# The first pair's x is read once, by channels, in duos of 1024 pixels of either half

## The chip, the cores and the metric

The kernel runs on one core of one Trainium2 chip. Its time is the device time of one execution in microseconds. The kernel before takes 2437.72 us, the median of three runs (2437.53, 2437.72 and 2442.13 us).

## The reference, cut to what matters

`x` has 8 images of 192 channels and 128 x 128 pixels, all in float32. It is normalised by groups (32 groups of 6 channels, one mean and one variance for each image and group), projected to 64 features, scanned by a GRU in four directions, projected back, averaged over the directions and added to `x`:

```python
def _scan_direction(x, Wi, bi, W_ih, W_hh, b_ih, b_hh, Wo, bo, transpose, reverse):
    b, c, h, w = x.shape
    xs = jnp.transpose(x, (0, 3, 2, 1)) if transpose else jnp.transpose(x, (0, 2, 3, 1))
    if reverse:
        xs = xs[:, :, ::-1, :]
    A, T = (xs.shape[1], xs.shape[2])
    seq = xs.reshape(b * A, T, c) @ Wi.T + bi
    hs = _gru_scan(seq, W_ih, W_hh, b_ih, b_hh)
    out = hs @ Wo.T + bo
    ...

def _gn(v, G=32, eps=1e-5):
    g = v.reshape(B_, G, C_ // G, H_, W_)
    m = jnp.mean(g, axis=(2, 3, 4), keepdims=True)
    s = jnp.var(g, axis=(2, 3, 4), keepdims=True)
    return ((g - m) / jnp.sqrt(s + eps)).reshape(v.shape)

x = x + (right + down + left + up) / 4.0      # each a _scan_direction(_gn(x), ...)
```

The projection of normalised x is a matmul with scaled weights: each row of `Wi.T` is multiplied by the channel's 1/std, and the means go into a bias. So the projection of an image can't begin before all of that image has been read once for its statistics.

## The kernel before, in words

Images go in four pairs, and a scan of 128 steps is run for each pair. The projected pair (`seq`, 64 KB a partition) stays in SBUF; image 0 of a pair has the upper 64 partitions of it and image 1 the lower 64. While pair g is scanned, the statistics and the projection of pair g+1 are woven between its steps. For the first pair there is nothing to weave them into: they stand alone before the first scan, and this stretch, the prologue, is what the change rewrites. The scans, the woven work and the ending stay as they are.

The prologue has two passes over the 25.2 MB of the pair.

- **Statistics.** SP loads each image flat, as 128 partitions of 96 KB (one and a half channels a partition), in 32 loads of 768 KB (rows of 6 KB) into four slots `x0[0..3]` of `work` (L506). The load into a slot waits until DVE has used it (`pro_used`). DVE takes 128 `bn_stats` of 384 elements (L1228) and two `bn_aggr` (L1135). Then a chain of small steps runs between PE, DVE and POOL: group means (L767), the variance about them, channel values (L771 to L774), the inverse root on POOL (L576), the scaled weights `wa`, `wb`, `wc` (L1180), the bias (L778 to L782, L1184).
- **Projection.** SP loads the pair again, by channels, as 32 tiles of 512 pixels (`load_x`): one load of 512 KB for channels 0 to 127 of both images over 128 partitions (L381, rows of 2 KB), and two of 128 KB for the upper 64 channels, of image 0 on partitions 0 to 63 and of image 1 on partitions 64 to 127 (L383). Nine slots of `work` hold tiles. PE takes six float32 matmuls of 256 columns a tile (L794, L797, L799), each two instructions. ACT adds the bias and writes `seq` (L684). The scan starts when all 32 tiles are written (`seq_written`).

The order on each engine is the order in which the code is written; engines meet at semaphores only. Every DMA of `x` is issued on SP's queue. ACT's queue issues the 44 small loads of weights first (L640), then writes, changes and reads back an identity in memory (L671 to L677); PE's first instruction waits for all 44 (`w_loaded`), and so does `weights_prepared` on DVE (L1041 to L1044), which stands after the statistics. POOL clears `hsum` (64 KB a partition, L570) at once. `hsum` sums the states in the scan, and nothing uses it in the prologue.

## Time and profile before

| | us |
|---|---|
| median of three runs | 2437.72 |
| slowest of the three | 2442.13 |
| span of the profiled execution, first to last instruction | 2441.8 |
| its own time, taken as the slowest run, 0.3 above the span | 2442.1 |
| first matmul of the first scan, from the span's start | 178.96 |

Columns of the views: the table by stage has the stretch, its length, the busy time (and number of instructions) of PE, PEld (weight loads of PE), DVE, ACT and POOL, the TensorE clock granted as a share of full speed, the mean busy share of the 16 DMA engines, and GB/s. The chain of waits runs back from the last instruction of the program to the first; a row has a start, a length and what was waited for. A row of the time line or of a queue's issues has a start, a length, the engine, the line and the operation. A DMA row in slices shows GB/s in 40 equal slices of its stretch; "us to landing" counts from the issue to the last byte. PE busy means that a matmul is under way; matmuls overlap, so it doesn't tell how many.

The span has four scans of some 550 us and two stretches without one: the prologue of 179 us at the front, and the last pair's way out at the end.

### The profile page before, as it was taken

The numbers are of one execution on the slowest core, as the hardware profiler recorded it, in microseconds if no ns is written. First come the engines' busy times: TensorE is split into PE (matmuls) and PEld (weight loads), VectorE is DVE, ScalarE is ACT, GpSimd is POOL, SyncE is SP. The second block draws the span as 40 slices with busy tenths as digits, with TensorE's granted clock in tenths as the row PEclk, the third lists the DMA queues.
The fourth block names the chain that finished last, engine by engine and source line by source line (L and its number), as shares of the span: only waits on it lengthen the run. The fifth ranks groups of instructions, "written<-read, shape, count | busy, mean of one in ns | idle before, by whom it ended". The sixth has DMA issues, their size and how long they took to land.

```text
span 2441.8 us, 81329 instructions
## 1 busy us (share of the span) xinstructions
PE 2153.7 (88%) x32176; PEld 1375.8 (56%) x32176; DVE 1997.7 (82%) x4912; ACT 1604.1 (66%) x3525; POOL 1537.6 (63%) x2119
## 2 busy tenths in 40 slices
PE   0579999899989999999989999999989999999983
PEld 0335555555556666556556666656656666666551
DVE  7309999877779999888879999888877878787883
ACT  0126666677767888677767888677767888887610
POOL 2007777667777777667777777667777777777710
PEclk9999999999999999999999999999999999999997
DMA  9993333255679999688989999689987666664379
GB/s 348 274 254 86 102 102 92 56 155 177 189 230 293 257 244 247 156 235 254 272 270 287 264 247 242 161 226 266 262 271 203 159 151 160 150 157 118 92 266 368
DMA packets 325721, 509.28 MB, mean 209 GB/s; under 512 B 24928, under 2 KB 140000, under 8 KB 325344
## 3 DMA queue, kind: packets, MB, share of 16 engines
q1 hardware_dynamic: 307296, 478.23, 70.3%
q10 hardware_dynamic: 18048, 25.85, 3.0%
q8 instruction: 257, 4.21, 0.7%
q14 instruction: 120, 0.98, 0.1%
HBM read 352.98 MB, written 151.01 MB: 206 GB/s over the span
## 4 chain that ended last, share of the span: by engine, by line
DVE 32%; PE 30%; ACT 17%; issue 7%; DMA 7%; POOL 4%; SPq 2%; ACTq 0%; DVEq 0%; POOLq 0%
PE bank L916 21%; DVE r L1059 10%; DVE r L1064 10%; ACT r L718 7%; ACT z L722 6%; DVE h L1078 6%; DMA work<-x 4%; DVE bank L1069 3%; PE bank L896 3%; ACT bank L726 2%; SPq L383 1%; POOL hsum L595 1%; POOL hsum L579 1%; DVE bn L1051 1%; PE bank L917 1%
## 5 line engine op out<-in xcount | busy, mean ns | idle before, releaser
L916 PE MATMUL bank<-h,wh 64*64 64x256 f32 x6144 | 1491.9, 385 | 119.4 <-DVE h L1078 97.4
L896 PE MATMUL bank<-seq,wx 64*64 64x256 f32 x6072 | 1519.8, 383 | 14.3 <-DVE r L1064 8.5
L898 PE MATMUL bank<-seq,wx 64*64 64x256 f32 x6072 | 1521.8, 383 | 0.7 <-issue 0.7
L917 PE MATMUL bank<-h,wh 64*64 64x256 f32 x6144 | 1493.6, 386 | 0.4 <-issue 0.4
L587 POOL TENSOR_TENSOR v<-z,h 128x256 f32<-128x256 f32 x1024 | 747.6, 731 | 596.2 <-ACT z L722 569.5
L916 PEld LDWEIGHTS bank<-h,wh 64*64 64x64 f32 x6144 | 711.4, 132 | 585.0 <-DVE h L1078 414.5
L896 PEld LDWEIGHTS bank<-seq,wx 64*64 64x64 f32 x6072 | 741.2, 132 | 189.3 <-DVE r L1064 106.0
L595 POOL TENSOR_TENSOR hsum<-hsum,h 128x256 f32<-128x256 f32 x1024 | 752.3, 735 | 127.5 <-DVE h L1078 101.4
L898 PEld LDWEIGHTS bank<-seq,wx 64*64 64x64 f32 x6072 | 739.4, 132 | 28.9
L917 PEld LDWEIGHTS bank<-h,wh 64*64 64x64 f32 x6144 | 700.8, 132 | 1.6 <-issue 1.2
L1059 DVE SCALAR_TENSOR_TENSOR r<-bank,bhh,r 128x256 f32<-128x256 f32 x1024 | 490.4, 479 | 254.5 <-ACT r L718 247.1
L722 ACT ACTIVATE z<-bank,brz 128x256 f32<-128x256 f32 x1024 | 486.2, 475 | 297.6 <-PE bank L917 279.7
L718 ACT ACTIVATE r<-bank,brz 128x256 f32<-128x256 f32 x1024 | 485.8, 474 | 144.5 <-PE bank L917 141.9
L726 ACT ACTIVATE bank<-r,bih 128x256 f32<-128x256 f32 x1024 | 486.0, 475 | 109.2 <-DVE r L1064 93.5
L1069 DVE SCALAR_TENSOR_TENSOR bank<-z,bank 128x256 f32<-128x256 f32 x1024 | 430.5, 420 | 75.2 <-ACT bank L726 73.1
L1078 DVE TENSOR_TENSOR h<-v,bank 128x256 f32<-128x256 f32 x1024 | 424.8, 415 | 32.2 <-POOL hsum L595 11.8
L1064 DVE TENSOR_TENSOR r<-bank,r 128x256 f32<-128x256 f32 x1024 | 430.6, 420 | 17.7
L864 PE MATMUL bank<-work,ident 64*64 64x256 f32 x888 | 239.0, 389 | 0.7 <-issue 0.7
L862 PE MATMUL bank<-work,ident 64*64 64x256 f32 x888 | 232.4, 382 | 0.0
L1051 DVE BATCH_NORM_STATS2 bn<-work 128x6 f32<-128x384 f32 x384 | 211.5, 551 | 0.0
L882 PE MATMUL bank<-work,wo_b 64*64 64x256 f32 x768 | 205.6, 386 | 0.0
L880 PE MATMUL bank<-work,wo_a 64*64 64x256 f32 x768 | 205.1, 385 | 0.0
(101 smaller groups left out, 2517.7 us busy)
## 6 DMA issues: line engine op xcount, KB each, us to landing
work<-x SPq DMA_DIRECT2D x384, 384.0 KB, 6.2
work<-x SPq DMA_DIRECT2D x144, 512.0 KB, 6.0
out<-work SPq DMA_DIRECT2D x192, 384.0 KB, 4.7
work<-x SPq DMA_DIRECT2D x288, 128.0 KB, 6.0
work<-x SPq DMA_DIRECT2D x32, 768.0 KB, 6.6
seq_next<-work SPq DMA_DIRECT2D x48, 512.0 KB, 6.2
work<-hsum_last SPq DMA_DIRECT2D x48, 512.0 KB, 6.7
seq<-x SPq DMA_DIRECT2D x16, 512.0 KB, 7.2
```

Of the source, the lines that this page charges most:

```text
L587: pool.tensor_tensor(v[:, c, :], z[:, c, :], h[:, c, (t + 1) % 2, :], ALU.mult).then_inc(v_ready[c], 1)
L595: pool.tensor_tensor(px, px, as_pair(h[:, c, t % 2, :], c), ALU.add).then_inc(h_added[c], 1)
L718: act.activation(r[:, c, :], rx_ps[c][:, 0:N2], ACT.Sigmoid, bias=brz[:, 0:1]).then_inc(r_ready[c], 1)
L722: act.activation(z[:, c, :], z_ps[c][:, 0:N2], ACT.Sigmoid, bias=brz[:, 1:2]).then_inc(z_ready[c], 1)
L726: act.activation(hn_ps[c][:, 0:N2], r[:, c, :], ACT.Tanh, bias=bih[:, 2:3]).then_inc(n_ready[c], 1)
L896: pe.matmul(as_pair(ps[LOW, :], c), wx[HIGH, gate, :], px[HIGH], start=start, stop=False, skip_group_check=True)
L898: return pe.matmul(as_pair(ps[HIGH, :], c), wx[LOW, gate, :], px[LOW], start=start, stop=False, skip_group_check=True)
L916: pe.matmul(ps[LOW, 0:N2], wh[LOW, gate, :], state[LOW], start=start, stop=True, skip_group_check=True)
L917: return pe.matmul(ps[HIGH, 0:N2], wh[HIGH, gate, :], state[HIGH], start=start, stop=True, skip_group_check=True)
L1059: dve.scalar_tensor_tensor(out=r[:, c, :], in0=hn_ps[c][:, 0:N2], scalar=bhh[:, 2:3], in1=r[:, c, :], op0=ALU.add, op1=ALU.mult).then_inc( ...
L1064: dve.tensor_tensor(r[:, c, :], rx_ps[c][:, N2:2 * N2], r[:, c, :], ALU.add).then_inc(t2_ready[c], 1)
L1078: dve.tensor_tensor(h[:, c, t % 2, :], v[:, c, :], hn_ps[c][:, N2:2 * N2], ALU.subtract)\
```

## The change

The first pair's x is read once, by channels, and stays in SBUF from the statistics to the projection.

- An image is split into 8 **duos**: 1024 pixels of its upper half and the 1024 at the same place of its lower half, all 192 channels, 1.57 MB. A duo is three loads: channels 0 to 127 of both halves over 128 partitions (1 MB, rows of 4 KB), and the upper 64 channels of the upper half on partitions 0 to 63 and of the lower half on partitions 64 to 127 (256 KB each).
- A duo lies in a **home** of 12 KB a partition: four in `work`, five in `hsum`. Image 0 and the first duo of image 1 fill the nine homes at once. The other seven duos of image 1 each wait until a duo of image 0 has been projected (`duo_projected`). `hsum` is therefore cleared later, in five pieces, as the homes in it are projected.
- The statistics are taken image by image from the duos, 6 `bn_stats` of 512 a duo. Group means are made with a matrix `same` (which channels share a group), which PE and DVE make in the prologue from the loaded selections; so `weights_prepared` is moved ahead, behind the first two duos of image 0.
- Order of the whole: load and count image 0, its chain, project it; load and count image 1, its chain, project it. The projection of a duo is 24 float32 matmuls of 64 x 64 on 256 columns in three phases of 8 (low channels straight, high channels, low channels crossed). Image 0 is written to `seq` by ACT in 4 pieces a duo; of image 1 ACT and DVE write two each.

```diff
-    PRO = SPART // XW
+    WHOMES = 4
+    HHOMES = 5
+    BLOCKS = TILES // 2
+    DUOS = BLOCKS // 2
+    DUO = 2 * TILE
+    first_home = [k if k < WHOMES - 1 else k + 1 for k in range(DUOS)]
+    second_home = [WHOMES - 1] + first_home[:DUOS - 1]
+    duo_order = (list(range(DUOS)), list(range(WHOMES, DUOS)) + list(range(1, WHOMES)) + [0])
+    FIRST_CLEARS = [(DUOS, 8 * XW, NB * HH * BW)] + [(DUOS + k + 1, 2 * k * XW, 2 * (k + 1) * XW) for k in range(4)]
+    SX_FREE_AT = DUOS + 4 + 2
...
# SP
                 elif pair == 1:
-                    sp.wait_ge(x0_used, 3 * WSLOTS + XPS)
+                    sp.wait_ge(duo_projected, SX_FREE_AT)
...
-            for j in range(PRO // 2):
-                for s in range(PSLOTS):
-                    if j > 0:
-                        sp.wait_ge(pro_used[s], j)
-                    ...
-            for i in range(TILES):
-                ...
-                load_x(x0[:, s], 0, i, x0_loaded[s])
+            for image in range(2):
+                for j in range(DUOS):
+                    s = duo_home[image][j]
+                    if image == 1 and j >= 1:
+                        sp.wait_ge(duo_projected, j)
+                    px = slice(j * DUO, (j + 1) * DUO)
+                    low = x_px[image, 0:CLOW, :].rearrange("c (k m) -> c k m", k=2)
+                    sp.dma_start(home[s][:, 0:2, :], low[:, :, px]).then_inc(block_loaded[s], 16)
+                    for k in range(2):
+                        at_px = k * (PX // 2) + j * DUO
+                        sp.dma_start(home[s][k * D:(k + 1) * D, 2, :], x_px[image, CLOW:C, at_px:at_px + DUO])\
+                          .then_inc(block_loaded[s], 16)
# POOL
-            for b in range(NB):
-                pool.memset(hsum[:, b], 0.0).then_inc(hsum_cleared, 1)
...
+            for after, lo, hi in FIRST_CLEARS:
+                pool.wait_ge(duo_projected, after)
+                pool.memset(hsum_flat[:, lo:hi], 0.0).then_inc(hsum_cleared, 1)
# PE
+            def make_same():
+                pe.wait_ge(w_ready, 5)
+                sel = (s_low[:, :], sel_both)
+                for k in range(2):
+                    for m in range(2):
+                        at_col = (2 * k + m) * P
+                        last = pe.matmul(same_ps[:, at_col:at_col + P], sel[k], sel[m], start=True, stop=True, ...)
+                last.then_inc(same_made, 1)
+            def first_phase(image, n, phase):
+                k = DUOS * image + n
+                ...
+                if phase == 0 and k >= 3:
+                    pe.wait_ge(seq_by_act, first_parts(ACT_PARTS, k - 2))
+                    ...
+                if phase == 2:
+                    pe.wait_ge(duo_crossing, k + 1)
+                for side in range(2):
+                    for a in range(2):
+                        for lower in range(2):
+                            out_lanes = HALVES[lower if a == 0 else 1 - lower]
+                            ...
+                            last = pe.matmul(blocked(ps, side), weights, half(px, side), ...)
+            def project_first(image):
+                pe.wait_ge(first_dve, NFD * image + 14)
+                first_phase(image, 0, 0)
+                first_phase(image, 0, 1)
+                for n in range(DUOS):
+                    if n + 1 < DUOS:
+                        first_phase(image, n + 1, 0)
+                    first_phase(image, n, 2)
+                    if n + 1 < DUOS:
+                        first_phase(image, n + 1, 1)
...
-            group_means(0)
-            channel_stats(0)
-            mean_bias(0)
-            pe.wait_ge(w_ready, 4)
-            project_first()
+            make_same()
+            for image in range(2):
+                first_group_means(image, 0, 0)
+                first_group_means(image, 1, 2)
+                first_mean_bias(image)
+                project_first(image)
# DVE
             def weights_prepared():
                 dve.wait_ge(w_loaded, 16 * N_WEIGHT_LOADS)
...
+                dve.tensor_tensor(sel_both, s_ha[:, :], s_hb[:, :], ALU.add).then_inc(w_ready, 1)
+                dve.wait_ge(same_made, 1)
+                for k, share in ((0, 2.0 / 3.0), (1, 1.0 / 3.0)):
+                    dve.tensor_scalar(first_rstd_w[:, 2 * k * P:2 * (k + 1) * P],
+                                      same_ps[:, 2 * k * P:2 * (k + 1) * P], share, None, ALU.mult)\
+                       .then_inc(same_ready, 1)
...
+            for j in range(2):
+                count_duo(0, j)
             weights_prepared()
+            for j in range(2, DUOS):
+                count_duo(0, j)
+            first_statistics(0)
+            for j in range(DUOS):
+                count_duo(1, j)
+            first_statistics(1)
+            project_first()
```

Three places in the instruction streams matter. The first is DVE's stream (VectorE). Before, at the end of the statistics pass, `w_loaded` is waited for behind all 128 `bn_stats` (`BN_STATS`; `bn` are its results, `work` the loaded x):

```order
L1228 BN_STATS bn<-work 128x6 [waits pro_loaded3]
L1228 BN_STATS bn<-work 128x6 x3
L1135 BN_AGGR mv<-bn 128x2 [waits pro_used2,pro_used3,pro_used1,pro_used0]
L1135 BN_AGGR mv<-bn 128x2
L1140 TENSOR_TENSOR sm<-mv,bank 128x2 [waits stat_pe,stat_dve]
L1144 TENSOR_TENSOR sm<-sm 128x2 [waits stat_dve]
L1148 TENSOR_TENSOR mv<-mv,sm 128x2 [waits stat_dve]
L1153 TENSOR_SCALAR sm<-bank 128x3 [waits stat_pe]
L1154 COPY sm<-bank 128x3
L1041 TENSOR_TENSOR brz<-bih,bhh 128x2 [waits w_loaded]
```

The wait came late there, as the tenth of these rows. Now it is the fifth row of DVE's whole program, and the two copies of `same` out of PSUM (`seq_first<-bank`) wait for PE as well:

```order
L1343 BN_STATS bn<-work 128x6 [waits block_loaded0]
L1343 BN_STATS bn<-work 128x6 x5
L1343 BN_STATS bn<-work 128x6 [waits block_loaded1]
L1343 BN_STATS bn<-work 128x6 x5
L1151 TENSOR_TENSOR brz<-bih,bhh 128x2 [waits w_loaded]
L1152 TENSOR_SCALAR wo_a<-wo_a 128x128
L1153 TENSOR_SCALAR wo_b<-wo_b 128x128
L1154 TENSOR_SCALAR wo_c<-wo_c 128x128
L1155 TENSOR_TENSOR seq_first<-s_ha,s_hb 128x128
L1158 TENSOR_SCALAR seq_first<-bank 128x256 [waits same_made]
L1158 TENSOR_SCALAR seq_first<-bank 128x256
L1343 BN_STATS bn<-work 128x6 [waits block_loaded2]
```

So 36 of image 0's 48 `bn_stats` moved behind the wait for the weights. The second place is SP's queue. Before, where the statistics pass ends and the projection's loads begin (`pro_used` is DVE's release of a slot):

```order
L506 DMA work<-x 128x1536 [waits pro_used2]
L506 DMA work<-x 128x1536 [waits pro_used3]
L381 DMA work<-x 128x2x512 [waits pro_used0]
L383 DMA work<-x 64x512 x2
L381 DMA work<-x 128x2x512 [waits pro_used1]
L383 DMA work<-x 64x512 x2
```

Now, from the last duo of image 0 to the third of image 1:

```order
L557 DMA hsum<-x 128x2x1024
L560 DMA hsum<-x 64x1024 x2
L557 DMA work<-x 128x2x1024
L560 DMA work<-x 64x1024 x2
L557 DMA work<-x 128x2x1024 [waits duo_projected]
L560 DMA work<-x 64x1024 x2
L557 DMA work<-x 128x2x1024 [waits duo_projected]
L560 DMA work<-x 64x1024 x2
```

The first 27 loads have no wait at all, and what releases the others is PE, where it was DVE that released the statistics' slots. The third place is PE's stream. Before, the last step of the chain and the first tile (`wc`, `wa`, `wb` are the scaled weights):

```order
L778 MATMUL bank<-sm,wi_high 128x1 [waits stat_dve]
L780 MATMUL bank<-sm,wi_low 64x1
L782 MATMUL bank<-sm,wi_low 64x1
L794 MATMUL bank<-work,wc 128x4x8x8 [waits x0_loaded0,stat_dve,w_ready]
L794 MATMUL bank<-work,wc 128x4x8x8
L797 MATMUL bank<-work,wa 64x4x8x8
L799 MATMUL bank<-work,wb 64x4x8x8
```

Now, the first two duos of image 0 (`seq_first` holds the scaled weights of the upper channels):

```order
L867 MATMUL bank<-sm,wi_high 64x1 x2
L893 MATMUL bank<-work,wa 64x4x8x8 [waits first_dve]
L893 MATMUL bank<-work,wa 64x4x8x8 x7
L893 MATMUL bank<-work,seq_first 64x4x8x8 x8
L893 MATMUL bank<-work,wa 64x4x8x8 x8
L893 MATMUL bank<-work,wa 64x4x8x8 [waits duo_crossing]
L893 MATMUL bank<-work,wa 64x4x8x8 x7
```

PE no longer waits for a load while it projects: what it projects has been counted, so it has landed.

## Rows read from the trace of the kernel before

**Rows 1.** busy time by stage, one stretch of the statistics, one of the projection
```profile
40.00:60.00 20.00, 0.00 (x0) 0.00 (x0) 18.49 (x41) 1.28 (x1) 0.00 (x0) 1.00 0.97 357
...
120.00:140.00 20.00, 13.50 (x75) 7.55 (x76) 0.00 (x0) 4.12 (x6) 0.00 (x0) 1.00 1.07 252
```

**Rows 2.** the chain that ended last, in order of time: start, length, what
```profile
18.43 1.95 DVE bn L1228 x4
...
76.59 3.65 DVE mv L1135 x2
...
162.05 13.93 DMA work<-x
...
178.22 0.70 ACT seq L684
178.96 0.43 PE bank L896
```

**Rows 3.** DMA, 40 slices of 441 to 453 us: three tiles of pair 1
```profile
GB/s 0 0 0 0 0 0 68 68 143 232 335 403 423 396 321 184 198 218 273 348 335 376 382 239 191 219 246 253 287 348 369 410 232 184 137 34 14 0 0 0
```

**Rows 4.** DMA, 40 slices of 1293 to 1305 us
```profile
GB/s 287 379 369 420 413 382 372 242 205 208 188 160 225 249 232 208 239 225 215 215 195 208 198 198 143 171 232 379 379 375 389 406 396 410 382 437 437 410 423 382
```

**Rows 5.** what SP issued around then: start, length
```profile
1289.43 1.26 SPq L465 DMA_DIRECT2D work<-x  x2
...
1293.60 0.38 SPq L420 DMA_DIRECT2D seq<-seq_next  x1
```

**Rows 6.** the last weight that ACT issued, and what it issued behind it
```profile
29.72 0.62 ACTq L640 DMA_DIRECT2D bhh<-b_hh  x1
30.38 0.61 ACTq L671 DMA_DIRECT2D ident_dram<-ident  x1
39.67 0.47 ACTq L674 DMA_DIRECT2D ident_dram<-ones  x1
```

**Rows 7.** landing of the 44 weight loads (L640)
```profile
DMA to landing us min/median/max: 6.3/7.2/9.7
```

**Rows 8.** SP's issues of tiles in the projection, 22 tiles apart
```profile
90.95 0.37 SPq L381 DMA_DIRECT2D work<-x  x1
...
159.93 0.59 SPq L381 DMA_DIRECT2D work<-x  x1
```

**Rows 9.** landing of such loads, 90 to 180 us
```profile
work<-x SPq DMA_DIRECT2D x23, 512.0 KB, 14.3
```

**Rows 10.** time line of the statistics' end and the first tiles
```profile
80.37 0.56 PE L767 MATMUL bank<-mv,s_avg 128*128 128x2 f32 x2 [80.37 <-DVE mv L1135]
...
81.64 0.59 PE L771 MATMUL bank<-mv,s_low 128*128 128x2 f32 x2 [0.71 <-DVE mv L1148]
...
83.54 0.16 DVE L1153 TENSOR_SCALAR sm<-bank 128x3 f32<-128x3 f32 x1 [1.96 <-PE bank L774]
...
84.05 0.21 DVE L1044 TENSOR_SCALAR wo_c<-wo_c 128x128 f32<-128x128 f32 x1
...
86.96 2.04 PE L794 MATMUL bank<-work,wc 128*128 128x256 f32 x4 [0.30 <-issue]
...
93.03 1.13 PE L794 MATMUL bank<-work,wc 128*128 128x256 f32 x4
...
95.10 1.13 PE L794 MATMUL bank<-work,wc 128*128 128x256 f32 x4
```

**Rows 11.** groups by line, 0 to 200 us: busy, mean ns, idle before
```profile
L684 ACT ACTIVATE seq<-bank,bseq 128x512 f32<-128x512 f32 x32 | 22.0, 687 | 109.7 <-PE bank L799 109.7
...
L570 POOL MEMSET hsum<- 128x2048 f32 x8 | 14.0, 1808 | 0.0
```

**Rows 12.** time line of PE in the scan, four quadrants at work
```profile
213.06 0.38 PE L916 MATMUL bank<-h,wh 64*64 64x256 f32 x1
...
213.08 0.38 PE L896 MATMUL bank<-seq,wx 64*64 64x256 f32 x1
...
213.28 0.38 PE L916 MATMUL bank<-h,wh 64*64 64x256 f32 x1
```

More of the change, by code:

```diff
@@ L1026, in finish_last @@
                     last.then_inc(fin_ready, 1)
[L1028 to L1032 removed]
+            make_same()
+            for image in range(2):
+                first_group_means(image, 0, 0)
+                first_group_means(image, 1, 2)
+                first_mean_bias(image)
+                project_first(image)
             for g in range(PAIRS):
@@ L1246, in _, with count_duo @@
-            seq_bias(0)
+            def count_duo(image, j):
+                s = duo_home[image][j]
+                uses = 2 if image == 1 and s in first_home else 1
+                dve.wait_ge(block_loaded[s], 48 * uses)
+                for k in range(3):
+                    for a in range(2):
+                        to = 6 * (2 * (2 * j + a) + k) if k < 2 else 6 * (TILES + 2 * j + a)
+                        ins = dve.bn_stats(bn[:, image, to:to + 6], home[s][:, k, a * TILE:(a + 1) * TILE])
+                ins.then_inc(block_counted, 1)
@@ new lines, in project_first @@
+            def project_first():
+                first_done(1, NFD)
+                for n in range(DUOS):
+                    dve.wait_ge(duo_projected, DUOS + n + 1)
+                    for lower in range(2):
+                        lanes, ps = first_out(DUOS + n, 1, lower)
+                        dve.tensor_scalar(seq[HALVES[0], :, first_rows(1, n, 1, lower), :], ps,
+                                          bseq_first[lanes, 1:2], None, ALU.add).then_inc(seq_by_dve, 1)
+            for j in range(2):
+                count_duo(0, j)
```

213 lines of the change are left out of this document (135 added, 78 removed).

## The prediction, made before the changed kernel was run

> **What bounds the kernel now.** I read the table by stage first, for the kind of limit in each part of the prologue, then the chain of waits for what ended last, then the DMA in slices. In the statistics the DMA engines are at a busy share of 0.97 and move 357 GB/s; in the projection they are at 1.07 and move only 252 GB/s, while PE, DVE and ACT have time left [rows 1]. The chain says the same: `DMA work<-x` up to the last tiles, with the statistics' chain from 76.59 to 86.96 us between the two passes, and PE's first matmul of the scan at 178.96 us [rows 2]. The prologue is a stretch by itself; whatever it loses or gains moves the end one for one, since the scans follow it unchanged. So the question is when the scan starts.
>
> Why is the projection slow at a full DMA share? In the scan three tiles of the same shape were loaded with nothing beside them. In slices of 0.3 us their rate goes up and down three times, some 400, then 184 to 220, then 380, then 190 to 250, then 410, then 184 [rows 3]. The high parts fit the 512 KB over 128 partitions, the low ones the two loads of 128 KB over 64 partitions: four slices of each, as 512 KB at 400 and 256 KB at 200 make it. The second look agrees: with two 64-partition loads (L465) ahead in the queue the rate is some 205 GB/s for 20 slices, then about 400 when a 2 MB load of 4 KB rows over 128 partitions comes up [rows 4, 5]. So I read the third of the bytes that go to half of the partitions as the slow part, and the changed kernel loads that third in the same way.
>
> **The change part by part.** The sum runs along the new chain to the scan's first matmul.
>
> *Weights, 40.0 us.* DVE now stops at the weights behind two duos. ACT issues the last weight at 29.72 us, and the weights land 6.3 to 9.7 us after their issue, 7.2 at the median [rows 6, 7]; the next step in ACT's queue, issued behind it, was complete by 39.67 [rows 6]. So the weights are there at 36 to 39.7 us, I take 37. New beside them is that SP issues 27 loads without a wait. In the projection SP's queue was so full that a tile's three loads took 3.1 us to issue (22 tiles from 90.95 to 159.93) and 14.3 to land, so 4.6 tiles were under way [rows 8, 9]. No row shows ACT issuing small loads beside a full queue. The bounds are 0 (a gain is excluded: ACT issues the same list from the same start) and the third rival's 25 us; the nearest rows are ACT's own (0.62 an issue, beside a DMA share near 1), so I take 3. Queued behind the waiting instruction are 36 of image 0's `bn_stats` and all of DVE's later work.
>
> *Making `same`, 4.7 us.* Six small DVE instructions took 0.72 us from 83.54 to 84.26 [rows 10]; with `sel_both` I take 0.9. Four matmuls of 128 x 128 on 128 columns: the four of L771 to L774 took 1.9, and L794's two of 256 columns, on a PE just set going, 2.04, so two such pairs are 4.1 [rows 10]; I take 3.0. Two copies out of PSUM of half the width of ACT's 0.69 us [rows 11]: at most 1.4, I take 0.8.
>
> *Counting image 0, 22.7 us.* Four `bn_stats` of 384 took 1.95 us [rows 2], 0.49 each; 512 elements make at most 0.65, and 0.62 if a sixth of it is fixed. 36 by 0.63 are 22.7. The load is hidden beside this: eight duos at 6.2 us (below) have landed by some 53 us, while DVE takes duo 7 up at 63.6. Image 0's counting thus ends at 67.4 (40.0 + 4.7 + 22.7).
>
> *Its chain, 9.3 us.* Before it took 10.4, 76.59 to 86.96 [rows 2, 10]. The two `bn_aggr` read 384 elements each in 3.65 us; now 192 and 96, 1.4, so 2.2 less. The group means take four matmuls for one; three more by 0.43 (the four of 1.9 us less their start) are 1.3 more. The bias step gains some 0.2.
>
> *First duo out of PE, 5.3 us.* In the scan four matmul instructions of the four quadrants start within 0.03 us and the next four 0.22 later [rows 12]. A phase is 16 such instructions, 0.86 us. The first `duo_projected` comes behind four phases, 3.5. The first two tiles took 6.07 where 2.07 is the pace [rows 10], 1.9 more at the start of a burst; I take 1.8 here and for image 1.
>
> *Loading seven duos of image 1, 45.2 us.* The DMA queue has been empty for some 20 us by then, which is the price of the homes. From the first `duo_projected` on, PE frees a duo every 2.6 to 2.8 us (three phases; ACT's four pieces by 0.69), and the load is the slower. By the tile's 252 GB/s [rows 1] 1.573 MB take 6.2 us, by the statistics' 357 only 4.4. The nearest row is the projection's, same partitions and same queue; longer rows may help a little, so 255: 7 by 6.17 are 43.2, and 2 for the first issue and the last landing. SP waits here with the next pair's chunks queued behind it; their first use is in the scan, and they may go two duos before it.
>
> A rule of the Trainium skill bears on this. SBUF — State Buffer, section "Door 1: The DMA port swizzle", says that 64 partitions reach 8 of the 16 ports, 196 GB/s at 1 MiB against 328 for 128. An estimate by these two for a third and two thirds of the bytes is 268 GB/s, 41 us for the seven duos in place of 43.2; the two levels show in [rows 3].
>
> *Image 1's last count, chain and projection: 3.8 + 9.3 + 24.2.* Six `bn_stats`, the chain as above, then 24 phases by 0.86, 20.7, with 1.8 for the start and 1.7 for the last evacuation (two pieces of 0.69 on ACT, two on DVE beside them, and the meeting). PE's matmuls are fewer in time than before, but nothing hides them here.
>
> *At nothing.* Image 0's evacuation lies beside PE and the loads. POOL's clearing took 14.0 us beside the first loads [rows 11]; now one piece of 3.6 us and four of 2.7 go beside the loads and the projection of image 1, the last behind its fifth duo with three duos, 7.8 us, as cover. Without it `add_h` of the first step would wait at most 2.7.
>
> Sum: 40.0 + 4.7 + 22.7 + 9.3 + 5.3 + 45.2 + 3.8 + 9.3 + 24.2 = 164.5 us, where the scan's first matmul was at 178.96: 14.5 less. Against the profiled execution's own 2442.1 that is 2427.6. The median of the runs shown is 4.4 below that execution, and I take the saving off the median: 2423.2.
>
> **The rivals.**
>
> 1. *The short rows were the limit.* With 4 KB rows and 1 MB loads the seven duos go at the statistics' 357 GB/s: 30.8 us for 43.2, and the scan starts at 152, the time is 2410.8. For it: 4 KB rows over 128 partitions ran at some 400 [rows 4, 5]. Against it: 2 KB rows did too [rows 3], so the rows are not what was slow. DMA: Bandwidth & Descriptors of the Trainium skill, section "Measured (HBM→SBUF, 128 partitions, SWDGE, issued from GpSimd)", gives 341 GB/s for 1 MB and asks for loads of that size; by it the duos would take 32.3 us. Chance 0.14.
>
> 2. *The 64-partition loads get worse, not better.* All of a duo goes at the low level of [rows 3], 200 GB/s: 7.9 us, 55 for the seven, 12 more. The scan starts at 176.5, the time is 2435.2, at the edge of no change. For it: in the projection the two kinds mix to 252, below the 300 that 400 and 200 would make. Chance 0.10.
>
> 3. *The weights starve behind SP, and the kernel is slower.* Place: ACT's queue from some 8 us on, when SP's queue is full. If ACT moves only when SP has issued its 27 loads, at 29 us (nine duos less the 4.6 under way, by 6.2), 34 weights by 0.63 are issued by 50 and land by 57 to 65 (7.2, or the 14.3 of a full queue). At 65 the scan starts at 189.5 and the time is 2448. It decides from 54.5 us on: later weights than that make the kernel slower than before, one for one. The whole prologue hangs on that wait, because DVE counts nothing behind it. Half of this, weights at 50 us, is no change within a few us, 2433. For it: SP's issues did stretch when its queue filled [rows 8]. Against it: the weights landed evenly in 6.3 to 9.7 us beside a DMA share near 1 [rows 7]. The Trainium skill's DMA: Bandwidth & Descriptors, section "Queues, rings and completion order", has each DMA engine take turns between the queues' rings; by that the weights land as before, and only their issue is in doubt. Chance 0.16, of which 0.08 slower.
>
> That the change doesn't read x once can be left out: the queue's rows show no second load.
>
> **How the numbers follow.** Forecast 0.60, from 2414 to 2430 (loads at 252 to 290 GB/s, weights at 37 to 44). A measurement can tell about 0.2% from no change, 4.9 us here. Faster: the forecast, rival 1, and the lighter half of rivals 2 and 3 in part, 0.79. Same: the rest of rival 2 and the middle of rival 3, 0.13. Slower: 0.08. The range of 8 in 10 leaves out the best of rival 1 and the worse half of rival 3: 2409 to 2438.
>
> **What would show it.** Right: DVE idle from some 15 to 37 us and more for the weights, then 36 `bn_stats` without a gap; GB/s near 255 in the image loads; a hole in the DMA from some 60 us to the first `duo_projected` at 82; the scan's first matmul near 164 us. Wrong: weights landing behind 50 us; image 1's duos landing every 4.5 us or every 8; PE's phases at 1.7 us, if the quadrants don't overlap here, which would add some 21 us to image 1's projection and make the forecast void.

## The result, and the profile after

The changed kernel is slower, by 0.7%. Its median is 2456.55 us over four runs (2452.73 to 2460.72), that of the kernel before 2439.47 over its own four; the ratio is 1.0068, with a 95% interval of 1.0052 to 1.0083. Forecast was 2423.2. The profiled execution took 2452.73 us with a span of 2450.9; before, the span was 2441.8. The later runs stand some 1.8 us above their spans; by that the profiled execution of before took about 2443.6 (an estimate) rather than the prediction's 2442.1. So the two profiles differ by 9.1 us where the medians differ by 17.1: the profiled run of before is some 4 us above its median, that of after as much below its own.

VectorE's time line in the prologue, after (start, length, instruction, idle time before it and what ended it), answers to [rows 2, 10]:

```profile
16.54 3.66 DVE L1343 BATCH_NORM_STATS2 bn<-work 128x6 f32<-128x512 f32 x6 [2.39 <-DMA work<-x]
60.76 0.16 DVE L1151 TENSOR_TENSOR brz<-bih,bhh 128x2 f32<-128x2 f32 x1 [40.56 <-DMA bhh<-b_hh]
...
64.43 3.65 DVE L1343 BATCH_NORM_STATS2 bn<-work 128x6 f32<-128x512 f32 x6
68.00 17.88 DVE L1343 BATCH_NORM_STATS2 bn<-hsum 128x6 f32<-128x512 f32 x30
85.91 1.02 DVE L1353 BATCH_NORM_AGGREGATE mv<-bn 128x2 f32<-128x192 f32 x1
...
94.84 0.16 DVE L1380 TENSOR_TENSOR bseq_first<-bank,bi 128x1 f32<-128x1 f32 x1 [0.42 <-PE bank L867]
...
109.69 0.69 DVE L1343 BATCH_NORM_STATS2 bn<-work 128x6 f32<-128x512 f32 x1 [11.12 <-DMA work<-x]
...
145.57 1.02 DVE L1353 BATCH_NORM_AGGREGATE mv<-bn 128x2 f32<-128x192 f32 x1
...
153.13 3.06 DVE L1370 TENSOR_SCALAR sm<-sm 128x2 f32<-128x2 f32 x1
...
157.35 0.16 DVE L1380 TENSOR_TENSOR bseq_first<-bank,bi 128x1 f32<-128x1 f32 x1 [0.42 <-PE bank L867]
```

Behind two duos VectorE stands still for 40.56 us, for the last weight; then 36 counts run without a gap. SyncE's first issue behind the first `duo_projected`, and PE's first matmul of the scan:

```profile
100.54 0.57 SPq L557 DMA_DIRECT2D work<-x  x1
```

```profile
181.78 0.40 PE L1004 MATMUL bank<-seq,wx 64*64 64x256 f32 x1 [1.70 <-ACT seq L738]
```

The scan starts 2.8 us later than in the profile of before, not 14.5 earlier. Term by term, from these starts:

| term | predicted | measured | from |
|---|---|---|---|
| weights there | 40.0 | 60.8 | brz starts |
| `same` | 4.7 | 3.7 | 60.76 to 64.43 |
| counting image 0 | 22.7 | 21.5 | to 85.91 |
| its chain | 9.3 | 8.9 | to 94.84 |
| first duo out | 5.3 | 5.7 | to 100.54 |
| seven duos of image 1 | 45.2 | 41.4 | to 145.57 less the last count |
| last count | 3.8 | 3.7 | six counts |
| chain of image 1 | 9.3 | 11.8 | 145.57 to 157.35 |
| projection | 24.2 | 24.4 | to 181.78 |

What answers to [rows 6, 7]: ScalarE's issues of weights (line 691), some of its first and last ones, and the landing of all; before, an issue took 0.62 us up to the last at 29.72.

```profile
14.50 0.62 ACTq L691 DMA_DIRECT2D bhh<-b_hh  x1
...
19.17 2.29 ACTq L691 DMA_DIRECT2D wo_c<-wo_t  x1
...
24.71 2.56 ACTq L691 DMA_DIRECT2D bo_unit<-bo  x2
...
41.53 0.62 ACTq L691 DMA_DIRECT2D bhh<-b_hh  x1
```

```profile
DMA to landing us min/median/max: 6.5/18.0/21.0
```

And SyncE's, as in [rows 8], each row two 64-partition loads:

```profile
9.42 4.11 SPq L560 DMA_DIRECT2D hsum<-x  x2
...
26.54 6.51 SPq L560 DMA_DIRECT2D hsum<-x  x2
...
33.81 5.80 SPq L560 DMA_DIRECT2D work<-x  x2
```

Both queues are slow at the same time. SyncE's loads stretch from 9 us on, ScalarE's from 18 us, and the last weight, issued at 41.53, landed some 19 us later.

The stages of after, as [rows 1] (PE, PE's loads, DVE, ACT, POOL busy; TensorE's granted clock, DMA share, GB/s), and the DMA in slices over 105 to 117 us, as [rows 3, 4]:

```profile
20.00:60.00 40.00, 0.00 (x0) 0.00 (x0) 0.20 (x1) 0.00 (x0) 0.00 (x0) 1.00 0.94 243
...
120.00:140.00 20.00, 0.00 (x0) 0.00 (x0) 14.10 (x24) 1.30 (x3) 0.00 (x0) 0.58 1.03 294
```

```profile
GB/s 410 396 437 219 191 219 205 260 273 218 191 287 259 273 396 410 423 396 464 355 314 164 164 178 218 328 232 232 232 246 205 259 369 437 410 423 410 355 355 205
```

The two levels are there again, about 400 and 200 to 260: rows of 4 KB changed nothing in them. The scans differ too. Pair 0's takes 534.4 us in after and 534.5 before, but from the first h (the state, which each step of the scan writes) of pair 1 to the last h of pair 3 it is 1620.8 us (721.00 to 2341.80) against 1615.3 (718.25 to 2333.54). Of the steps of these pairs 24 differ by more than 0.3 us, some one way and some the other. The one that differs most is step 52 of pair 1, 4.04 us before and 5.75 after. The first h of steps 51 and 52, before and then after, and PE in between, after:

```profile
932.99 0.41 DVE L1078 TENSOR_TENSOR h<-v,bank 128x256 f32<-128x256 f32 x1
...
937.03 0.41 DVE L1078 TENSOR_TENSOR h<-v,bank 128x256 f32<-128x256 f32 x1
```

```profile
935.13 0.41 DVE L1194 TENSOR_TENSOR h<-v,bank 128x256 f32<-128x256 f32 x1
...
940.88 0.41 DVE L1194 TENSOR_TENSOR h<-v,bank 128x256 f32<-128x256 f32 x1
```

```profile
937.62 0.43 PE L1006 MATMUL bank<-seq,wx 64*64 64x256 f32 x1 [1.36 <-issue]
```

PE waits for "issue": no semaphore that the profile shows held it up. Three of the experiments are on this. The queue that loads TensorE's program, in after (packets, MB, share); before it had 257 packets and 4.21 MB:

```profile
q8 instruction: 261, 4.28, 0.7%
```

### The profile page after: what moved, and what is told of

The parts are those of the page before. It is cut to its first block, busy times and chain, and to the rows that moved or that the text cites. A ratio compares the mean times of both kernels' runs of the same rounds, so it can differ in the third digit from the quotient of the medians.

```text
span 2450.9 us, 82093 instructions
## 1 busy us (share of the span) xinstructions
PE 2139.3 (87%) x32600; PEld 1391.1 (57%) x32600; DVE 2013.3 (82%) x4913; ACT 1613.3 (66%) x3541; POOL 1538.2 (63%) x2117
## 4 chain that ended last, share of the span: by engine, by line
PE 33%; DVE 31%; ACT 16%; issue 7%; DMA 5%; POOL 3%; ACTq 2%; SPq 1%; DVEq 0%; POOLq 0%
PE bank L1024 22%; DVE r L1175 10%; DVE r L1180 9%; ACT r L773 7%; ACT z L777 6%; DVE h L1194 6%; DVE bank L1185 3%; PE bank L1004 2%; PE bank L893 2%; ACTq L691 2%; ACT bank L781 2%; PE bank L1025 1%; POOL hsum L640 1%; DMA hsum_last<-hsum 1%; POOL hsum L624 1%
## 5 line engine op out<-in xcount | busy, mean ns | idle before, releaser
L640 POOL TENSOR_TENSOR hsum<-hsum,h 128x256 f32<-128x256 f32 x1024 | 752.0, 734 | 126.7 <-DVE h L1194 101.7
```

The lines of the kernel that those rows point to most:

```text
L640: pool.tensor_tensor(px, px, as_pair(h[:, c, t % 2, :], c), ALU.add).then_inc(h_added[c], 1)
```

## The experiments

Theory A: ScalarE's weight loads starve behind SyncE's unwaited loads, and the wait on them holds up 36 counts (rival 3 of the prediction). Theories S2 and L: the scans lost time as well, by L through where TensorE's program is cut for loading. In the readings below, "from bias to aggregate" is the stretch from image 0's last statistics step to image 1's first (50.7 us in after, 94.84 to 145.57); less 9.4 for the first duo out and the last count it gives the seven duos.

**The weights' wait behind all eight duos.**

```
-            for j in range(2):
+            for j in range(8):
                 count_duo(0, j)
             weights_prepared()
```

> VectorE counts all eight duos of the first image before it waits for the weights (in the changed kernel the wait stands behind two duos). Theory A (the weights that land at 60.8 us hold up 36 of the 48 counts, which cost 21.4 us behind them): the counts run while the weights load and end at 54 to 60 us, the wait ends at about 60.8 as before, 'same' takes 3.7 us, the first chain starts at about 64.4 instead of 85.9, and the scan starts at about 160.4 us instead of 181.8. Rival D (the x rows of the first image land so late that the counts are bound by them anyway): the counts end at 75 us or later and the scan starts at 172 us or later. On the 17 us between the two kernels' medians, of which the profile shows only 2.8 before the scan: if the rest is spread of the runs (theory S1) the time is near 2439.5 - 18.6 = 2421 us; if the changed kernel loses 6 to 14 us in the scans whatever its start (theory S2) it is 2427 to 2435 us.

Measured: 2436.22 us median (10 runs), ratio to before 0.9994 (0.998 to 1.0009); the scan starts at 156.9.

```profile
49.12 3.66 DVE L1343 BATCH_NORM_STATS2 bn<-hsum 128x6 f32<-128x512 f32 x6 [1.36 <-DMA hsum<-x]
54.57 0.16 DVE L1151 TENSOR_TENSOR brz<-bih,bhh 128x2 f32<-128x2 f32 x1 [1.80 <-DMA bhh<-b_hh]
```

The counts lie beside the loads and end at 52.8; the weights come last, 1.80 us behind them (6 us sooner than in the first profile). Theory A holds, rival D falls. The 36 counts were on the path only because of the wait ahead of them. The time is 1 us above the slow end of S2: a start 22 us ahead of the profile of before brought a median only 3.8 us below before's. The profiled run, at 2431.66 us, is the fastest of the ten, so its start may be an early one; the weights came 6 us later in other profiles of the same loads.

**Two duos in flight.**

```
+                    if 2 <= DUOS * image + j <= DUOS:
+                        sp.wait_ge(block_loaded[first_home[DUOS * image + j - 2]], 48)
```

> SyncE waits for the landing of duo j-2 before it issues duo j of the first image (and the first of the second image), so that at most two duos are queued; VectorE's order is unchanged. Theory A (ScalarE's weight loads are held up by the backlog of SyncE's loads): ScalarE's last weight is issued at 30 to 33 us instead of 41.5, lands about 10 us later instead of 19, the wait on brz ends at 38 to 43 us instead of 60.8, and the scan starts at 160 to 165 us. Rival B (the weights are late because the rows are 4 KB and take turns with them, whatever is queued): two duos of 1.5 MB suffice to hold them up, the wait ends at 55 us or later, and the scan starts at 176 us or later.

Measured: 2436.18 us median (10 runs), ratio 0.9988 (0.9969 to 1.0007); the scan starts at 164.95. ScalarE's last weight is issued at 29.3, as before. Its weights' wait, and their landing:

```profile
38.64 0.16 DVE L1153 TENSOR_TENSOR brz<-bih,bhh 128x2 f32<-128x2 f32 x1 [18.90 <-DMA bhh<-b_hh]
```

```profile
DMA to landing us min/median/max: 6.3/8.7/11.5
```

The rows are 4 KB as in after and the DMA stays as busy (share 0.94 and 247 GB/s over the first 60 us in either kernel); only the backlog is gone, and with it the delay. Rival B falls, A is shown: weights beside two duos land nearly as [rows 7] had them (8.7 us at the median for 7.2), beside nine they do not.

**The two 64-partition loads as one, the halves as outer axis.**

```
-                    for k in range(2):
-                        ...
-                        sp.dma_start(home[s][k * D:(k + 1) * D, 2, :], x_px[image, CLOW:C, at_px:at_px + DUO])...
+                    high = x_px[image, CLOW:C, :].rearrange("c (k m) -> k c m", k=2)
+                    sp.dma_start(home[s][:, 2, :], high[:, :, px])...
```

> The two loads of 64 partitions of a duo become one of 128 partitions with the same rows of 4 KB (the source has the two halves of the image as an outer axis, then the channels). Theory W (a load of 64 partitions has half the engines at work, so the mean falls to 264 GB/s where the loads of 128 run at about 400): the seven duos of the second image take 29 to 33 us instead of 41.4, and the scan starts 8 to 12 us earlier, at 170 to 174 us, if the first image's part is unchanged. Rival N (what spreads a load over the engines is something else than its partitions, such as the outer axis of the source): 41 us or more for the seven duos, and the scan at 181 us or later. The first image's part may shorten as well where the backlog goes sooner: by up to 5 us.

Measured: 2544.4 us median, ratio 1.0433 (1.0408 to 1.0458). In slices over 90 to 115 us:

```profile
GB/s 131 52 52 52 52 52 151 236 334 275 269 242 210 59 46 52 52 52 52 52 52 46 26 52 52 52 52 52 52 52 52 52 52 52 52 52 52 52 52 52
```

About 52 GB/s, an eighth of the 410 that all 16 engines move, with a DMA share of some tenth. By these figures two engines moved it (16 by an eighth), one for each half. Rival N held, and the question of the 64 partitions was not reached. DMA: Bandwidth & Descriptors of the Trainium skill, section "Why a DMA increments its semaphore by 16 and not by 1", says that the slowest axis that isn't 1 sets how many engines share a load; the trace agrees, with 2 of them for an axis of 2.

**As many bytes in one plain 128-partition load.** It loads channels 0 to 127 twice and leaves out the upper 64.

```
-                    for k in range(2):
-                        ...
+                    sp.dma_start(home[s][:, 2, :], x_px[image, 0:CLOW, px]).then_inc(block_loaded[s], 16)
```

> The changed kernel with the two 64-partition loads of a duo (256 KB each) replaced by one 128-partition load of 512 KB in the same rows of 4 KB; it reads the first 128 channels a second time in place of the upper 64, so the first pair's upper channels are not the ones wanted. Bytes and rows per duo are unchanged. Theory W3 (the 64-partition loads are what holds the mean at 264 GB/s): the seven duos of the second image take 28 to 32 us instead of 41.4 and no slice falls to 200 to 250 GB/s. Rival N3 (the rate is that of the upper channels' place in memory or of small loads as such, or of the mix of reads): 38 us or more. By W3 the first image's loads end some 10 us earlier too, and the weights with them, at 48 to 53 us; the scan starts at 160 to 165 us.

Measured: one run, 2428.36 us; weights at 44.43 and the scan from 156.65, both some 4 us sooner than W3 had them. The slices over 88 to 112 us:

```profile
GB/s 410 423 403 410 287 239 355 410 416 430 410 382 416 416 430 423 423 423 410 416 410 403 410 396 416 403 416 416 403 403 410 423 403 403 410 416 410 403 410 416
```

The low level is gone but for one dip. From bias to aggregate it is 40.8 us, so the seven duos take 31. Theory W3 holds.

**Two 64-partition loads of 512 KB.**

```
-                    sp.dma_start(home[s][:, 0:2, :], low[:, :, px])...
+                    sp.dma_start(home[s][:, 0, :], low[:, 0, px])...
                     for k in range(2):
-                        ...
+                        of = slice(k * D, (k + 1) * D)
+                        sp.dma_start(home[s][of, 1:3, :], low[of, :, px])...
```

> The changed kernel with other loads of the same bytes in rows of 4 KB: per duo one load of 128 partitions and one row each (512 KB), and two loads of 64 partitions and two rows each (512 KB each, 128 rows as in the wide load). The third row of each home gets lower channels a second time in place of the upper 64, so the first pair's upper channels are not the ones wanted. The wide load ran at about 415 GB/s with 128 partitions; the question is whether 64 partitions or the small size (256 KB, 64 rows) made the loads of 64 partitions run at 200 to 250. Theory P64 (the partitions): two thirds of the bytes now run at 200 to 250 GB/s, a duo takes about 0.5 MB / 400 + 1.05 MB / 210 = 6.3 us, the seven duos of the second image 43 to 50 us. Rival S256 (the size, so something paid per load or per row of an engine): all runs at about 400, the seven duos take 28 to 33 us.

Measured: one run, 2467.32 us; weights at 65.54, 58.4 us from bias to aggregate, so 49 for the seven duos. Over 112 to 150 us:

```profile
GB/s 207 298 289 224 211 246 211 216 285 280 216 233 237 207 241 272 229 229 233 216 216 250 267 233 211 237 229 207 237 267 246 216 224 237 211 229 285 246 216 220
```

Twice the size, as many rows as the wide load, and still 207 to 298. The 128-partition third doesn't stand out as a stretch near 400 here. Of the two theories P64 holds: it is the 64 partitions, not the size. Both this form and the wide load read channels 0 to 127 twice, so that isn't what made the wide load fast. SBUF — State Buffer, section "Door 1: The DMA port swizzle", of the Trainium skill, on which the prediction drew, agrees.

**The upper half's loads on ScalarE's queue.**

```
# SP
-                    for k in range(2):
+                    for k in range(1 if image == 1 and j >= 1 else 2):
...
# ACT
+                        if image == 0 and n + 1 < DUOS:
+                            ...
+                            act.dma_start(home[t][HIGH, 2, :], x_px[1, CLOW:C, at_px:at_px + DUO])...
```

> The changed kernel, with the upper half's 64-partition load of duos 1 to 7 of the second image issued from ScalarE's queue instead of SyncE's, at the same release; the rest is the same. The one-load form took 13 to 14 us a duo at about 50 GB/s, which says that a load is spread by its outer axis; the question here is why a 64-partition load runs at 200 GB/s although all engines are busy in it. Theory W2 (64 partitions are what limits: only half of SBUF's partitions receive at a time, and two queues side by side fill both halves): the seven duos take 29 to 33 us instead of 41.4, and the scan starts at 170 to 174 us. Rival N2 (rows of 64 channels are slow from the memory's side, or turn-taking gives each half its share): 39 us or more, the scan at 179 to 183 us.

Measured: 2456.55 us median (4 runs), ratio 1.0073 (1.0057 to 1.0089); 50.8 us from bias to aggregate. Nothing gained. The scan started at 176.7 because the weights' wait ended at 55.88. Whether two halves side by side would run at 400 stays open: from 119.5 us on ScalarE's queue had no x to move, while 4.46 MB of SyncE's still came until some 137, so the two lay side by side only in part.

**The first clear between the two inverse roots.**

```
-            for after, lo, hi in FIRST_CLEARS:
+                if image == 0:
+                    after, lo, hi = FIRST_CLEARS[0]
+                    pool.wait_ge(duo_projected, after)
+                    pool.memset(hsum_flat[:, lo:hi], 0.0).then_inc(hsum_cleared, 1)
+            for after, lo, hi in FIRST_CLEARS[1:]:
```

> GpSimd's first clear of hsum (128x4096, 3.51 us) stands between the two inverse roots instead of behind the second one, so it runs at about 117 to 122 us, beside counts that wait for x. Theory P (the clear beside the second chain holds up VectorE's scaling of 128x2 for 3.06 us): that scaling takes 0.2 to 0.3 us, the second chain takes about 8.7 us instead of 11.5, and the scan starts at about 179.0 instead of 181.8 us. Rival Q (the 3.06 us is VectorE's own, such as a first use of that form, and the clear only coincides with it): it takes 3 us again, and the scan starts at 181 to 182.5 us. The time falls by 2.8 us by P, which is less than the spread of the runs, so the trace decides.

POOL's clear in after, then the same clear and VectorE's scaling in the experiment:

```profile
152.65 3.51 POOL L648 MEMSET hsum<- 128x4096 f32 x1
```

```profile
118.02 3.51 POOL L649 MEMSET hsum<- 128x4096 f32 x1 [24.81 <-PE bank L897]
...
159.62 0.17 DVE L1374 TENSOR_SCALAR sm<-sm 128x2 f32<-128x2 f32 x1
```

The scaling takes 0.17 us instead of 3.06, the chain 8.9 instead of 11.8 (152.06 to 160.97), and the three counts beside the moved clear keep their 0.6 us each. P holds, for VectorE. It does not hold for each of its instructions: in after, a `tensor_tensor` of the same 128x2 ran beside the clear in 0.16 us, just ahead of the scaling:

```profile
152.93 0.16 DVE L1368 TENSOR_TENSOR sm<-sm 128x2 f32<-128x2 f32 x1
```

The scan nevertheless starts at 185.05, since image 1's loads took 6.4 us more (57.1 from bias to aggregate); the median is 2454.73 us, ratio 1.006 (1.0033 to 1.0088). The Trainium skill's SBUF — State Buffer, section "Who interferes with whom", has `tensor_scalar` among the instructions that can contend with GpSimd for a shared pair of ports, and says that the later one is blocked for the whole of the other's instruction. The trace agrees: 153.13 to 156.19 lies inside the clear's 152.65 to 156.16 to within 0.03 us.

**TensorE's program, 49 matmuls more in after.**

```
+                    for _ in range(49):
+                        pe.matmul(stat_ps[:, 30:31], s_low[:, :], s_low[:, 0:1], start=True, stop=True, ...)
```

> The changed kernel with 49 small matmuls more, into an unused column of a bank, behind the projection of the first image, where TensorE waits for x until about 142 us. Nothing else is touched. In the profiles the scans of pairs 1 to 3 take 1620.8 us in the changed kernel and 1615.3 in the one before, pair 0's scan 534.4 in both; the difference lies at a few steps where TensorE waits for 'issue' while the DMA is full, such as step 52 of pair 1 (4.04 us before; 5.75, 4.93, 6.02 and 5.47 in the changed kernel and the first experiments). Theory L (TensorE's program is loaded in pieces of 16 KB, 257 for 4.21 MB, and a piece that is late costs by where its first instruction stands in the step; 16,088 matmuls of four instructions and 1,621 waits make some 256 to a piece; the change put 827 instructions more ahead of the scans, which is 59 beyond three pieces): 49 matmuls of four instructions are 196 more, which with the 59 make a whole piece, so the boundaries fall where they fell before: step 52 of pair 1 takes 4.05 us, pairs 1 to 3 take 1615 to 1617 us, and the time is 4 to 14 us below the changed kernel's 2456, at 2442 to 2452. Rival M (the scans are slower for another reason, such as other homes in SBUF or SyncE's order): step 52 takes 5 to 6 us, pairs 1 to 3 take 1620 us or more, and the time is 2453 to 2459.

Measured: 2450.14 us median (6 runs, 2445.17 to 2454.84), ratio 1.0041 (1.0026 to 1.0056). Steps 51 and 52 of pair 1:

```profile
938.96 0.41 DVE L1198 TENSOR_TENSOR h<-v,bank 128x256 f32<-128x256 f32 x1
...
943.00 0.41 DVE L1198 TENSOR_TENSOR h<-v,bank 128x256 f32<-128x256 f32 x1
```

4.04 us again, and 1614.2 us for pairs 1 to 3. With more instructions the kernel is 6.4 us faster by medians, though the intervals of the two ratios to before overlap (after has 1.0052 to 1.0083).

**The kernel before with 15 matmuls more.** The same line, in a loop of 15 ahead of the first group means.

> The kernel before with 15 small matmuls more at the start of TensorE's program, where it waits for the first statistics: 60 instructions, which put the boundaries of the 16 KB pieces where the changed kernel has them. Theory L (late pieces of TensorE's program): the scan still starts at 178 to 180 us, but step 52 of pair 1 takes 5 to 6 us instead of 4.04, pairs 1 to 3 take 1620 to 1625 us instead of 1615.3, and the time is 5 to 14 us above before's 2440. Rival M (another reason): step 52 takes 4.05 us and the time is within 2 us of before's.

Measured: 2441.99 us median (12 runs), ratio 1.0014 (1.0001 to 1.0028). Steps 51 and 52:

```profile
924.33 0.41 DVE L1080 TENSOR_TENSOR h<-v,bank 128x256 f32<-128x256 f32 x1
...
929.25 0.41 DVE L1080 TENSOR_TENSOR h<-v,bank 128x256 f32<-128x256 f32 x1
```

The longer step, 4.92 us, comes to the old kernel with the shift. Pairs 1 to 3 take 1617.8 us and the time rises by 2.3 us: the place is as L says, the price below its 5 to 14 by the median (the interval goes up to 6.8). The scan started at 169.84, 9 us earlier than in the profile of before, with the old projection's DMA at 269 to 279 GB/s where [rows 1] have 252. So the start moves by that much from run to run in the old kernel as well.

**After once more**, unchanged.

> The changed kernel once more, unchanged, to see how far its start moves from run to run. The scan of its first profile starts at 181.7 us; the forms with its start left as it was (49 matmuls more) and with the clear moved start at 185.5 and 185.0, where the seven duos of the second image took 3 to 6 us longer. If that is spread of the loads: the weights' wait ends at 55 to 62 us, the seven duos take 40 to 48 us, the scan starts at 178 to 188 us; step 52 of pair 1 takes 4.9 to 6.1 us again.

Measured: 2456.42 us. Weights at 60.81, scan from 183.33, step 52 5.47 us, pairs 1 to 3 1620.8. All inside what was expected. The weights come between 60.76 and 61.26 in the four profiles that have the wait and the loads ahead of it as in after, but at 54.57 and 55.88 in two forms with the same first loads (the wait behind eight duos, the second queue), so they too can move by some 6 us.

**All of it together**, the edits of the second, sixth and seventh experiment with the weights' wait behind six duos; and then the same without the second queue but with the 49 matmuls (two changes at once).

> All of it together: two duos in flight for the first image, the weights' wait behind six duos, GpSimd's first clear between the two inverse roots, and the upper half's loads of the second image on ScalarE's queue. By the first experiments' terms: weights at about 39 us, the first image counted at about 50, first chain 8.6, first duo out 6, seven duos 30 (or 41 if two queues bring nothing), last count 3.7, second chain 8.6, projection 24.8: the scan starts at 132 to 137 us (143 to 148), 42 to 47 (31 to 36) before that of the kernel before; with 5 to 14 us lost in the scans of pairs 1 to 3 that is 2402 to 2414 us (2413 to 2425). Rival: where the shorter start brings loads or clears together that were apart, the scan starts after 150 us and the time is above 2425.

> The version with all changes, without the second queue (which brought nothing) and with the 49 small matmuls behind the first image's projection, which put the boundaries of TensorE's program pieces where the kernel before has them. The scan starts at 151 to 155 us as in the version with all changes (151.6). By theory L step 52 of pair 1 takes 4.05 us, the scans of pairs 1 to 3 take 1614 to 1617 us, and the time falls by 4 to 8 us from that version's 2426.2, to 2418 to 2422. Rival M2 (the boundaries matter little; the 6 us between the changed kernel and its form with 49 more matmuls were spread): the time stays at 2424 to 2428 us.

Measured: 2426.2 us median (4 runs), ratio 0.9942 (0.9927 to 0.9957), and 2422.23 (6 runs), ratio 0.9925 (0.9908 to 0.9942). Both are faster than before, by 0.6 and 0.75%; between the two the intervals overlap, and the second lies just above L's 2418 to 2422. The first starts its scan at 151.7, not at 143 to 148: its image 0 is counted at 55.9 instead of 50, and the seven duos took 44 us. That is past the 150 and above the 2425 of its rival, though no new collision shows; the loads took longer than the sum had them. Its weights' wait costs nothing now:

```profile
44.46 0.14 DVE L1162 TENSOR_TENSOR brz<-bih,bhh 128x2 f32<-128x2 f32 x1
```

In the second the scan starts at 153.99, step 52 takes 4.05 us and pairs 1 to 3 take 1617.3, 1618.7 in the first. Over all profiles, step 52 takes 4.04 to 4.05 us with the old boundaries (three kernels) and 4.65 to 6.02 with the new (eleven profiles, the 15-matmul form among them); pairs 1 to 3 take 1615.6 us in the mean and 1621.0. The step tells the two apart in every profile, the sum only in the mean.

The traces show how the step is held up. Counted through TensorE's recorded stream (weight loads, matmuls, semaphore instructions; 66,802 in after, some 256 to each of its 261 pieces), all ten profiles of changed kernels with the new boundaries stop in step 52 before the same instruction, number 22,467; the 15-matmul form stops before number 21,699, three pieces of 256 earlier. In all eleven TensorE goes on 1.24 to 1.61 us after a piece of 16,384 bytes has landed on the instruction queue. In the two forms with 49 matmuls the same place comes 256 later, at number 22,723: there the piece had landed 1.65 and 2.07 us ahead, and TensorE ran through. So a late piece is shown as the cause for this step; for the rest of the 5.5 us it is not shown.

## Why the prediction was wrong

**The step that failed is the weights' term.** It took 40.0 us as the sum of ScalarE's issues as before (0.62 each, the last at 29.72) and 3 us for the neighbourhood of SyncE's loads. Measured were 60.8: 20.8 us more, which alone is more than the 14.5 forecast. All other terms together came out 3.5 us below their 124.5. The prediction saw the place and the mechanism, as its rival 3, with weights at 57 to 65 and 54.5 as the point from which the kernel is slower, and gave it 0.16. That the 60.8 lies in its 57 to 65 is in part luck: rival 3 had ScalarE stand still until SyncE had issued all its loads, at 29 us, then the last weight issued by 50 and landed 7.2 to 14.3 later. By the rows SyncE's last issue ended at 39.6, ScalarE went on issuing beside it, slowly, its last weight went out at 41.53, and it landed some 19 us later. What the prediction leaned on was [rows 7], an even landing beside a DMA share near 1. But there SyncE waited before its issues, with four loads of 768 KB in flight at most, where the changed kernel issues nine duos of 1.57 MB: the share of busy time does not tell how deep the queue is. [Rows 8] had already shown issues stretching behind a full queue, on the one engine that had one. Two duos in flight, with the same bytes and rows, bring the weights back to 38.6. What inside the queues holds ScalarE's loads back is not shown. The Trainium skill's rule on turns between rings (DMA: Bandwidth & Descriptors, "Queues, rings and completion order"), cited for rival 3, was read there as "weights land as before". Their landing took 18.0 us at the median instead of 7.2, so the trace speaks against that reading; it also left open what an issue costs, and both queues' issues stretched.

**Mis-sized terms.** Image 1's seven duos took 41.4 us for 45.2, and its two levels are the partitions' (512 KB over 128 partitions at 410, over 64 at 210 to 290). That 64-partition loads are the slow third, and that the change keeps them, was right; rivals 1 and 2 fell. `same`, the counts and the projection are within 1.2 us. The granted clock fell to 0.58 in 120 to 140 us, where TensorE had nothing to do (from 130 on it stood at 0.50, the lower of its two levels, 1.2 GHz), and was 0.93 over the projection; the projection still took 24.4 for 24.2.

**"At nothing", wrong.** The moved clear was costed by whether `add_h` waits for it. What it did was to stand beside the second chain and hold up one scaling for 2.9 us: the chain 11.8 for 9.3.

**"Since the scans follow it unchanged", wrong.** This step failed as well, and the form with two duos in flight shows it apart from the first. Its weights are there at 38.64 us and its scan starts at 164.95, where the sum had 40.0 and 164.5; yet its median is 2436.18, 13.0 above the 2423.2. Against the profile of before its scan starts 14.0 us earlier, but its span is only 4.1 us shorter (2437.7): 8.7 us go in pairs 1 to 3 (1624.0) and 1.2 behind them. In after, pair 0's scan did follow unchanged. Pairs 1 to 3 took 5.5 us more in the profile, and the shift of TensorE's program accounts for the step that differs most, 1.71 of the 5.5, both ways; the rest is open. The prediction took what lies behind the prologue as fixed without asking whether the program ahead of it had the same length. Its base was low too: over four runs and more, the medians of before are 2439.47 to 2440.88, for its 2437.72.

**What the 17.1 us are made of.** Between the two profiles 9.1: 2.8 of a later scan, 5.5 in pairs 1 to 3, 0.8 behind them. The remaining 8 are the profiles' places among their runs, by the estimate of 2443.6. By all profiles with the old and the new start left as they were, the scan starts at 174.4 before (two) and at 183.6 after (three: 181.8, 183.3, 185.6), 9.2 us apart; with 5 for the scans that makes 14. The rest is not settled, and neither is why the same loads run at 252 GB/s in one execution and 270 in another.

## What to carry to other kernels

A wait on small loads that another queue issues should be priced by the depth of the queue beside it, not by the DMA's busy share; limit what is in flight or put the wait where nothing is queued behind it, and try both. An instruction that moves off the path still has to be held against every engine at work at its new place. And where two kernels differ in instructions ahead of a long unrolled loop, look at the loop's steps one by one before the difference is put down to spread. And where a profile gives the saving, say where its run stands among the others: the start of the scan moved by 9 us between two profiles of the old prologue.

## What was not expected of the hardware

- A GpSimd `memset` of 128x4096 (3.51 us) held a VectorE `tensor_scalar` of 128x2 for 3.06 us (0.17 without it), while counts (`bn_stats`, 0.6 us) and a `tensor_tensor` (0.16) beside the same clear ran as ever.
- ScalarE's issue of a load grew from 0.62 to as much as 2.3 us while SyncE's queue was full, and SyncE's own two from 1.25 to 6.51.
- A load whose outer axis is 2 ran at 52 GB/s; as many bytes with an outer axis of 128 ran at 410.
- TensorE's program came in 261 pieces of 16.4 KB (257 before) on a queue of its own, and where a piece begins decided whether one step took 4.04 or 4.65 to 6.02 us: TensorE waited until 1.24 to 1.61 us after the piece had landed. Runtime: NRT & Kernel Launch of the Trainium skill, section "Instruction fetch mechanics", has blocks of 256 instructions and calls the cost of crossing one mostly hidden; in pair 0's scan the trace agrees, beside the fuller DMA of pairs 1 to 3 it does not.
